# A three-step edge ring, earlier spreads, split logits and a reordered tail in a two-layer graph-attention kernel

## The edit

It has five parts. The edge tiles get a ring of three steps: the third step's tiles lie in four views of the arena that are free then. The spreads of the next group stand behind a group's second step instead of its third, and behind the `q` product or the value product of the next graph, which move from steps 3 and 7 to steps 1 and 5. The second group's sums go to `work0` instead of `acc[0]`, so that step 4 and step 8 wait for an older copy. The logits' second third goes to partitions 64 and up of `acc[1]`, ScalarE copies that half to SBUF, and VectorE adds the halves and takes the minimum in one instruction. In the tail `turn_sums` of the last tile stands ahead of the scores of pair 1, and on VectorE `divide` of the last tile ahead of their maxima; in the second norm the last tile's shift and normalisation stand ahead of the first tiles' copies. The two late gate sums move one step forward on VectorE.

```diff
-    ("k", 0): 2, ("k", 1): 3, ("k", 2): 5, ("q", 0): 1, ("q", 1): 4, ("q", 2): 0,
+    ("k", 0): 2, ("k", 1): 3, ("k", 2): 5, ("q", 0): 1, ("q", 1): 4, ("q", 2): 1,
...
-    ("fin", 0): 0, ("fin", 1): 0, ("fin", 2): 1, ("fin", 3): 1,
+    ("num", 1): 0, ("fin", 0): 0, ("fin", 1): 0, ("fin", 2): 1, ("fin", 3): 1,
...
-          + both("s", 0, 3) + [("fin", 2), ("v", 3)] + both("s", 1, 0) + [("fin", 3)])
+          + both("s", 0, 3) + [("fin", 2), ("v", 3), ("fin", 3)] + both("s", 1, 0))
...
+        spare = [view(at, N) for at in (20, 22, 24, 36)]
...
+        def edge_at(n, j):
+
+            return spare[j] if n % 3 == 2 else edge[:, n % 3 * HG + j]
...
             def last_edge(b, n):
-                if n >= 2:
-                    pool.wait_ge(agg_done, b * STEPS + n - 1)
+                if n >= 3:
+                    pool.wait_ge(agg_done, b * STEPS + n - 2)
...
             def sums_copy(b, g):
                 act.wait_ge(agg_done, b * STEPS + (g + 1) * TT)
-                nc.scalar.activation(numT[:, g], acc[0][:], ACT.Copy).then_inc(num_drained, 1)
+                if g == 1:
+                    mark_drained(nc.scalar.activation(numT[:, g], bank_of(b, "num", 1)[:], ACT.Copy), b, "num", 1)
+                else:
+                    nc.scalar.activation(numT[:, g], acc[0][:], ACT.Copy).then_inc(num_drained, 1)
...
                 adj_copy(b, 2)
+                norm2(b, 3)
+                adj_copy(b, 3)
                 turned_high(b, 1, 0)
                 turned_high(b, 1, 1)
-                norm2(b, 3)
-                adj_copy(b, 3)
                 turned_high(b, 1, 2)
...
+                act.wait_ge(logits_b_full, b + 1)
+                nc.scalar.activation(rows_b, acc[1][64:64 + ROWS], ACT.Copy).then_inc(logits_b_ready, 1)
...
-                    if n % TT == 0 and n > 0:
+                    if more and n == 4:
+                        qk_hi_copy(b + 1, 2, "q")
+                    if n % TT == 1 and n > 1:
                         sums_copy(b, n // TT - 1)
-                    if more:
-                        if n == 5:
-                            qk_hi_copy(b + 1, 2, "q")
-                        if n == 9:
-                            value(b + 1, 0)
+                    if more and n == 8:
+                        value(b + 1, 0)
...
             def edges(b, n):
-                    if j == 0 and n >= 2:
-                        dve.wait_ge(agg_done, b * STEPS + n - 1)
+                    if j == 0 and n >= 3:
+                        dve.wait_ge(agg_done, b * STEPS + n - 2)
...
+                shifts(b, 1, TT - 1)
                 turned_low(b, 1, 0)
-                shifts(b, 1, TT - 1)
                 turned_low(b, 1, 1)
...
                 dve.wait_ge(logits_full, b + 1)
+                dve.wait_ge(logits_b_ready, b + 1)
+                settle(dve)
...
-                rows = acc[1]
+                rows = rows_s
+                nc.vector.tensor_tensor_reduce(rows_s, acc[1][0:ROWS], rows_b, 1.0, 3.0e38, ALU.add, ALU.min,
+                                               dstat[0:ROWS, 1:2]).then_inc(dstat_step, 1)
+                dve.wait_ge(dstat_step, s0 + 1)
                 nc.vector.tensor_reduce(dstat[DROW:ROWS, 0:1], rows[DROW:ROWS], AX_X, ALU.max).then_inc(dstat_step, 1)
-                nc.vector.tensor_reduce(dstat[DROW:ROWS, 1:2], rows[DROW:ROWS], AX_X, ALU.min).then_inc(dstat_step, 1)
...
+                gate_sum(b, 2)
                 drained(dve, b, "uq", 0)
                 for n in range(STEPS):
                     edges(b, n)
-                    if n < 2:
-                        gate_sum(b, n + 2)
+                    if n == 0:
+                        gate_sum(b, 3)
...
-                    if more and t == TT - 1:
-                        maxima(b + 1, 1, 0)
                     inverse_den(b, t)
                     divide(b, t)
+                if more:
+                    maxima(b + 1, 1, 0)
...
             def logits(b, c):
-                ins = nc.tensor.matmul(acc[1][0:ROWS], wsd_f[:, c], th[:, c], start=(c == 0), stop=(c == FC - 1))
-                if c == FC - 1:
-                    ins.then_inc(logits_full, 1)
+                lo = 64 * (c % 2)
+                ins = nc.tensor.matmul(acc[1][lo:lo + ROWS], wsd_f[:, c], th[:, c], start=(c < 2), stop=(c > 0),
+                                       skip_group_check=True)
+                if c > 0:
+                    ins.then_inc((logits_b_full, logits_full)[c - 1], 1)
...
             def aggregate(b, n):
-                if c == 0 and g > 0:
-                    pe.wait_ge(num_drained, START + b * NG + g)
+                num = bank_of(b, "num", 1) if g == 1 else acc[0]
+                if c == 0 and g == 1:
+                    bank_free(pe, b, "num", 1)
+                if c == 0 and g == 2:
+                    pe.wait_ge(num_drained, START + b * 2 + 1)
...
                     aggregate(b, n)
-                    if n % TT == TT - 2 and n < STEPS - 2:
+                    if more and n == 1:
+                        query_key(b + 1, 2, "q")
+                    if more and n == 5:
+                        values(b + 1, 0)
+                    if n in (1, 5):
                         for j in SPREADS:
                             spread(b, n // TT + 1, j)
-                    if more:
-                        if n == 3:
-                            query_key(b + 1, 2, "q")
-                        if n == 7:
-                            values(b + 1, 0)
...
                 if more:
                     values(b + 1, 3)
+                turn_sums(b, 3)
+                if more:
                     scores(b + 1, 1, 0)
-                turn_sums(b, 3)
```

More of the change, by code:

```diff
@@ L90 @@
              ("feat", 0), ("feat", 1), ("feat", 2), ("tok", 0), ("tok", 1), ("tok", 2), ("tok", 3),
-             ("gate", 0), ("gate", 1), ("uq", 0), ("gate", 2), ("gate", 3), ("q", 2), ("v", 0)]
+             ("gate", 0), ("gate", 1), ("uq", 0), ("gate", 2), ("gate", 3), ("q", 2), ("num", 1), ("v", 0)]
           + both("s", 0, 0) + both("s", 0, 1) + [("v", 1), ("fin", 0)] + both("s", 0, 2) + [("v", 2), ("fin", 1)]
-          + both("s", 0, 3) + [("fin", 2), ("v", 3)] + both("s", 1, 0) + [("fin", 3)])
+          + both("s", 0, 3) + [("fin", 2), ("v", 3), ("fin", 3)] + both("s", 1, 0))
 START_UP = ([("norm1", t) for t in range(TT)]
@@ L208, in build @@
         r_full = view(30, N)[0:NH1]
+        rows_s = view(32, N)[0:ROWS]
+        rows_b = view(34, N)[0:ROWS]
         t_ring = view(38, 2, N)
@@ L259, in build @@
         th_ready = sem("th_ready")
+        logits_b_full = sem("logits_b_full")
+        logits_b_ready = sem("logits_b_ready")
         logits_full = sem("logits_full")
@@ L436, in last_edge @@
                 pool.wait_ge(max_ready, b * STEPS + n + 1)
-                if n >= 2:
-                    pool.wait_ge(agg_done, b * STEPS + n - 1)
-                nc.gpsimd.tensor_tensor(edge[:, (n * HG + HG - 1) % 8], t_ring[:, n % 2], adjT[:, n % TT],
+                if n >= 3:
+                    pool.wait_ge(agg_done, b * STEPS + n - 2)
+                nc.gpsimd.tensor_tensor(edge_at(n, HG - 1), t_ring[:, n % 2], adjT[:, n % TT],
                                         ALU.mult).then_inc(last_edge_ready, 1)
@@ L844, in edges @@
                         dve.wait_ge(r_spread, b * NH1 + g * HG + SPREADS.index(j) + 1)
-                    if j == 0 and n >= 2:
-                        dve.wait_ge(agg_done, b * STEPS + n - 1)
+                    if j == 0 and n >= 3:
+                        dve.wait_ge(agg_done, b * STEPS + n - 2)
                     q = DROW + g * HG + j
-                    nc.vector.scalar_tensor_tensor(out=edge[:, (n * HG + j) % 8], in0=score[j][:],
+                    nc.vector.scalar_tensor_tensor(out=edge_at(n, j), in0=score[j][:],
                                                    scalar=uqT[:, c, q:q + 1], in1=adjT[:, c],
@@ L924, in attention @@
                     turned_low(g + 1, 0, 2)
+                pT_copy(g, 1, 3)
+                if more:
                     turned_low(g + 1, 0, 3)
-                pT_copy(g, 1, 3)
                 if fin:
@@ L1146, in context @@
                 if p == 0 and c == 0:
-                    pe.wait_ge(num_drained, START + b * NG)
+                    pe.wait_ge(num_drained, START + b * 2)
                 if p == 2 and c == 0:
@@ L1206, in aggregate @@
                     pe.wait_ge(ctx_ready, (b + 1) * NPAIR)
-                if c == 0 and g > 0:
-                    pe.wait_ge(num_drained, START + b * NG + g)
+                num = bank_of(b, "num", 1) if g == 1 else acc[0]
[3 more added lines that the diff above has]
+                    pe.wait_ge(num_drained, START + b * 2 + 1)
                 for j in range(HG):
                     f = (g * HG + j) * DH1
-                    nc.tensor.matmul(acc[0][j * DH1:(j + 1) * DH1], h_tok[:, c, f:f + DH1],
```

(12 more changed lines are left out.)

## The computation

```python
def _L0_gnn_ref(seq_inputs, Wq, bq, Wk, bk, Wv, bv, Wf, bf, graph_mask):
    q, k, v = (_heads(seq_inputs @ W + b) for W, b in ((Wq, bq), (Wk, bk), (Wv, bv)))
    scores = jnp.einsum('bhqd,bhkd->bhqk', q, k) / np.sqrt(HEAD_SIZE)
    bias = jnp.where(graph_mask, 0.0, NEG)[:, None]
    probs = jax.nn.softmax(scores + bias, axis=-1)
    ctx = jnp.einsum('bhqk,bhkd->bhqd', probs, v)
    ...
    return ctx @ Wf + bf

def _L1_gnn_ref(feat_in, adj, W, b, w_src, w_dst, H_w, H_b):
    h = jnp.einsum('bnd,ade->bane', feat_in, W)
    th = jnp.tanh(h)
    attn = jnp.einsum('bane,aeo->bano', th, w_src) + jnp.swapaxes(jnp.einsum('bane,aeo->bano', th, w_dst), 2, 3)
    attn = jnp.where(attn >= 0, attn, LEAKY_ALPHA * attn)
    attn = jax.nn.softmax(jnp.where(~adj[:, None, :, :], -999.0, attn), axis=-1)
    feat_out = jnp.einsum('banm,bame->bane', attn, h) + b
    ...
    gate = jax.nn.sigmoid(feat_in @ H_w.T + H_b)
    return gate * jax.nn.elu(feat_out) + (1.0 - gate) * feat_in

h = jnp.maximum(_layernorm(x, axis=-1), 0.0)
x = x + _L0_gnn_ref(h, ..., adj)
h = jnp.maximum(_layernorm(x, axis=-1), 0.0)
x = x + _L1_gnn_ref(h, adj, ...)
```

## The kernel as it stood

| | kernel before |
|---|---|
| median of 3 runs | 1903.73 us |
| profiled execution, its own time | 1904.39 us |
| span of its profile | 1902.6 us |
| PE busy | 1778.2 us (93%) |
| DVE busy | 1347.1 us (71%) |
| ACT busy | 1101.0 us (58%) |
| POOL busy | 1034.6 us (54%) |
| chain that ended last | PE 65%, DVE 14%, issue 8%, ACT 6%, POOL 5% |
| granted TensorE clock, mean | 0.992 |

### One profiled run, no edit

One profiled execution on the slowest core, in us unless ns is written; L12 is line 12 of the kernel. 1 busy time (PEld: TensorE's weight loads), 2 busy tenths in 40 slices (PEclk: granted clock), 3 DMA queues, 4 the chain that ended last, 5 costly groups with the idle time before them and its releaser, 6 DMA issues.

```text
span 1902.6 us, 36049 instructions
## 1 busy us (share of the span) xinstructions
PE 1778.2 (93%) x10992; PEld 1073.8 (56%) x10992; DVE 1347.1 (71%) x3114; ACT 1101.0 (58%) x2215; POOL 1034.6 (54%) x1287
## 2 busy tenths in 40 slices
PE   6899999999999999999999999999999999999985
PEld 4565646557464564646657465574646646465561
DVE  4678577776767767677775777767677676776846
ACT  3566555665555656556665556655556565566643
POOL 4256464564556546465564645645565564654635
PEclk9899999999999999999999999999999999999998
DMA  4000100001010010100001010010100101000000
GB/s 147 18 17 11 46 6 33 22 8 41 6 50 6 12 37 6 50 6 29 21 13 42 6 33 22 12 38 6 50 6 12 37 6 50 6 17 18 9 9 17
DMA packets 38112, 46.43 MB, mean 24 GB/s; under 512 B 2624, under 2 KB 38080, under 8 KB 38080
## 3 DMA queue, kind: packets, MB, share of 16 engines
q1 hardware_dynamic: 38080, 46.03, 7.6%
HBM read 33.44 MB, written 12.58 MB: 24 GB/s over the span
## 4 chain that ended last, share of the span: by engine, by line
PE 65%; DVE 14%; issue 8%; ACT 6%; POOL 5%; DVEq 1%; DMA 0%; ACTq 0%; POOLq 0%
PE score L1073 13%; PE work L1073 13%; PE acc L1211 7%; PE acc L1156 7%; PE score L1130 7%; PE work L1141 6%; PE acc L1215 6%; DVE arena L848 4%; ACT arena L563 3%; PE acc L1175 2%; POOL arena L432 2%; POOL arena L439 2%; PE score L1196 2%; DVE stats L759 2%; DVE xres L829 2%
## 5 line engine op out<-in xcount | busy, mean ns | idle before, releaser
L848 DVE SCALAR_TENSOR_TENSOR arena<-score,uqT,adjT 128x512 f32<-128x512 f32 x576 | 392.4, 743 | 80.8 <-PE acc L1215 41.0
L405 POOL TENSOR_SCALAR arena<-arena,rinv 128x512 f32<-128x512 f32 x384 | 281.6, 751 | 209.4 <-DVE rinv L810 209.4
L563 ACT ACTIVATE arena<-sm,nmax 128x512 f32<-128x512 f32 x384 | 273.3, 713 | 148.4 <-DVE nmax L804 147.3
L439 POOL TENSOR_TENSOR arena<-arena,adjT 128x512 f32<-128x512 f32 x192 | 224.1, 1167 | 157.6 <-ACT arena L603 153.2
L804 DVE CUSTOM_DVE_ANT_0 sm<-score,mask 128x512 f32<-128x512 f32 x384 | 247.9, 686 | 76.5 <-PE score L1130 75.2
L1141 PEld LDWEIGHTS work<-ident_f,arena 128*128 128x128 f32 x1536 | 168.7, 141 | 146.5 <-DVE arena L814 77.6
L1141 PE MATMUL work<-ident_f,arena 128*128 128x128 f32 x1536 | 219.9, 281 | 25.1 <-DVE arena L859 18.5
L1211 PE MATMUL acc<-arena 128*32 128x512 f32 x1536 | 203.8, 602 | 39.6 <-DVE arena L848 21.6
L1156 PE MATMUL acc<-arena,v_tok 128*64 128x512 f32 x768 | 199.8, 613 | 6.2 <-DVE arena L814 6.2
L600 ACT ACTIVATE arena<-score,nqT 128x512 f32<-128x512 f32 x192 | 130.1, 678 | 122.8 <-PE score L1196 92.6
L1215 PE MATMUL acc<-arena,u_den 128*3 128x512 f32 x1536 | 200.9, 592 | 0.0
(11 more groups left out here) (163 smaller groups left out, 3915.3 us busy)
## 6 DMA issues: line engine op xcount, KB each, us to landing
x_in<-in_x SPq DMA_DIRECT2D x16, 768.0 KB, 4.7
xb<-in_x SPq DMA_DIRECT2D x16, 768.0 KB, 4.5
out_x<-xres SPq DMA_DIRECT2D x64, 192.0 KB, 1.9
adj_u<-in_adj SPq DMA_DIRECT2D x16, 256.0 KB, 2.8
arena<-in_wk SPq DMA_DIRECT2D x1, 576.0 KB, 5.9
arena<-in_wq SPq DMA_DIRECT2D x1, 576.0 KB, 6.9
arena<-in_wv SPq DMA_DIRECT2D x1, 576.0 KB, 8.0
arena<-in_wf SPq DMA_DIRECT2D x1, 576.0 KB, 8.8
```

The lines of the kernel that those rows point to most:

```text
L405: nc.gpsimd.tensor_scalar(pr, pr, rinv[:, p, t, i:i + 1], 1.0, ALU.mult, ALU.mult).then_inc(probs_ready, 1)
L439: nc.gpsimd.tensor_tensor(edge[:, (n * HG + HG - 1) % 8], t_ring[:, n % 2], adjT[:, n % TT], ALU.mult).then_inc(last_edge_ready, 1)
L563: nc.scalar.activation(probs[p % 2 * 2 + i][:, t], sm[:, n % NSM], ACT.Exp, scale=-1.0, bias=nmax[:, p, t, i:i + 1], accum_out=rsum[:, p, ...
L848: nc.vector.scalar_tensor_tensor(out=edge[:, (n * HG + j) % 8], in0=score[j][:], scalar=uqT[:, c, q:q + 1], in1=adjT[:, c], op0=ALU.max, o ...
```

## On the chip

The kernel now needs 4.6% less time.

The kernel after the change takes 1814.99 us (median of 4 runs, 1814.55 to 1815.52) against 1903.3 us before, a ratio of 0.9536 with a 95% interval of 0.952 to 0.9553. The profiled execution's span is 1812.7 us; TensorE's mean granted clock is 0.99 in both.

The account below looks back on a forecast made before the run. TensorE, busy for 93% of the span, was taken to bound the kernel. 25 + 14 + 11 + 8 = 58 us, with small gaps 62 us, off 1903.7 us gave 1842 us, range 1822 to 1872 us.

Parts of the forecast that it names:

- its four pieces: Whole kernel: gains of 25 us (edge steps), 14 us (logits), 11 us (tail) and 8 us (second norm), summing to 58 us.
- the 4 us added for small gaps: TensorE's issue: small gaps closing beside the waits may add some, taking the 58 us to 62 us.
- those three waits: Edge steps: TensorE's waits at each group's third step vanish, 1.55 us a graph, 25 us in 16 graphs.
- The tail: Attention's start: reordering takes most of the 18.5 us division wait, but turning the last tile now waits; 11 us gained.
- The second norm: Second norm: its 11.9 us wait loses about 8 us, since the copies moved back may arrive last.
- The logits: Logits products, 2.77 us for three: two side by side save a third, 0.9 us a graph, 14 us in all.
- The way in which it could have become slower: Edge steps: early spreads stall TensorE about 1.5 us once or twice a graph, ending near 1925 us; slower given 0.06.

## Afterwards

### Why the prediction was right in its mechanism and wrong in its size

The main cause of the 88.3 us is that TensorE, which was busy for 93% of the time, hardly waits for VectorE's edge tiles any more: 21.6 us of such waits were listed before, 5.9 us after. The ring of three steps and the early spreads together, without the rest, took 39.5 us away (1903.75 to 1864.28 us). They bring far more as a pair than one by one: with the ring alone the kernel took 1883.84 us, 19.9 us less, and with the early spreads alone 1912.16 us, 8.4 us more. The early spreads let VectorE go from one group to the next without a stop; with a ring of two it then stands idle for 2.99 us, because the slot that it needs is freed only by TensorE's aggregate, and TensorE waits for it at the first step of the next group. With the ring alone it still stops at the late spread.

That the kernel would be faster, that TensorE's waits are what counts, and that VectorE would run through the group's end while TensorE has a product of the next graph was right. The forecast of 1842 us missed by 27 us: three of its four pieces were too small, a fifth had no term, and the 4 us added for small gaps do not make up for that. The step that failed is the price of a wait. The forecast took it from the idle time that the profile lists, which counts from the end of the matmul before, and the profile only models that end. An aggregate has two halves of eight matmuls, for the sums and for the denominators. Here are the three waits in the kernel before, an edge step, the tail's and the second norm's, and under them the tail's and the norm's transposes in the kernel after:

```profile
1064.24 1.04 PE L1211 MATMUL acc<-arena 128*32 128x512 f32 x8
1065.10 1.04 PE L1215 MATMUL acc<-arena,u_den 128*3 128x512 f32 x8
1066.69 1.06 PE L1211 MATMUL acc<-arena 128*32 128x512 f32 x8 [0.55 <-DVE arena L848]
...
977.27 0.80 PE L1141 MATMUL work<-ident_f,arena 128*128 128x128 f32 x4
979.30 0.67 PE L1141 MATMUL work<-ident_f,arena 128*128 128x128 f32 x4 [1.23 <-DVE arena L859]
...
1027.76 0.49 PE L1088 MATMUL score<-ident_f,hn 128*128 128x128 f32 x3
1028.86 0.55 PE L1088 MATMUL score<-ident_f,hn 128*128 128x128 f32 x3 [0.61 <-ACT hn L533]
1029.34 0.50 PE L1073 MATMUL score<-hT_hi,wq_hi 128*128 128x512 f32 x1
...
1042.13 1.09 PE L1161 MATMUL work<-ident_f,arena 128*128 128x128 f32 x8
...
980.87 0.82 PE L1108 MATMUL score<-ident_f,hn 128*128 128x128 f32 x6
981.48 0.50 PE L1093 MATMUL score<-hT_hi,wq_hi 128*128 128x512 f32 x1
```

- **The edge steps**: what failed is "those three waits sum to 1.55 us a graph, 25 us". With this part alone 39.5 us went. A half aggregate is shown with 1.04 us, but in a row without waits the next one starts 0.86 us after it (1064.24 to 1065.10 us). So the third step of the second group should have started at 1065.10 + 0.86 = 1065.96 us; it started at 1066.69 us, 0.73 us late, where 0.55 us is listed. The three together were 0.73, 0.73 and 0.66 us late, 2.12 us. Some 0.6 us a graph more is in fewer changes between kinds of work, now that product and spread stand side by side: to the next start the spread takes 1.02 us instead of 1.12, the q product 2.21 instead of 2.30, the value product 1.69 instead of 1.78, and two of the changes away from an aggregate are gone. The forecast said that these would cost the same as before. About 0.2 us is lost again at the second and the eleventh aggregate, which leaves roughly the 2.58 us a graph.
- **The tail** (the last tile's sums and division ahead of the next scores): 11 us were counted, and with this order put back the kernel took 1832.16 us, 17.2 us more. It is the same mistake: the attention's second transpose was listed with 1.23 us of idle time and was 1.53 us late (979.30 us, where in a row without waits it starts about 0.50 us after the first, at 977.77 us); the new order's own price, about 0.5 us, is no larger than was feared.
- **The second norm** (the last tile normalised ahead of the copies): 8 us were counted, and with the old order back the kernel took 1827.20 us, 12.2 us more. The same mistake again: 0.61 us was listed, but from the start of the last transposes to the next product it was 1.58 us and is now 0.61 us, 0.97 us less. The feature products wait a little instead and take back 0.24 us of it, near what the forecast had taken off, so that the logits start 0.73 us earlier.
- **The attention**: nothing was counted. The change also puts VectorE's copy of a turned tile ahead of a lower half that is not needed so soon, a moved line that the list of five parts doesn't name, and 7.0 us came back when that one copy was put back (1821.97 us). The wait that it removes stood in the profile before, 6.2 us in 14 graphs at the context product. The forecast passed over these lines of the diff.
- **The logits**: 14 us were forecast, and by the starts the stretch lost 0.86 us a graph, 13.8 us in 16. No run tried it by itself.

The four pieces that runs measured sum to 39.5 + 12.2 + 17.2 + 7.0 = 75.9 us. That leaves 12.4 of the 88.3 us for the logits and for the gate sums, close to the 13.8 us by the starts, so there is hardly any overlap between the pieces. The way in which it could have become slower, a stall of TensorE behind the early spreads, was a true one: it is what happened with the ring of two, where the kernel took 1912.16 us. With the ring of three it isn't there; 0.6 us in the whole run is listed for the spreads' waits.

The Trainium skill says in "Perfetto Trace Analysis", section "Identifying the Most-Contended Engine", that matmul busy time is no good measure of how close a kernel is to its roofline, because pipelined instructions look smaller in the trace. This case bears out the warning but not the direction: here the shown times look larger, since an instruction shown as 1.04 us is followed after 0.86 us, and so the waits look smaller, 1.55 us instead of 2.12 us in the edge steps.

### What to carry to other kernels

Where TensorE bounds the kernel, a wait's price is how late the next matmul starts against the same place in a row without waits, not the idle time that stands beside it. When two engines hand tiles to each other through a ring, an earlier start of the producer may pay only with a slot more, as it did here: test the two together, since each alone can bring half or even lose. Go through every moved line of a diff and look up whether one of the profile's recurring short waits ends at it; 0.4 us in each graph made 7.0 us here.

### What the runs showed of the hardware

Two products with 44 output partitions each, one at partition 0 and one at partition 64 of the same PSUM bank, ran side by side: the three logits products took 1.91 us instead of 2.77 us. The time shown for one instruction hardly changed (604 ns against 598 ns in the mean); what changed is that two of them now start within 0.01 us of each other, where before each started 0.43 us or more after the last. The Trainium skill's "TensorE: Matmul & The Clock Gate", section "Why this matters for your kernels", says that small outputs placed at different column groups run at the same time; this trace agrees with two groups.

A change between an aggregate, with outputs 32 and 3 partitions wide, and a product over all 128 partitions costs TensorE about 0.1 us here even where no wait is listed: the second half of an aggregate is followed after 0.86 us by another aggregate, but after 0.97 to 1.00 us by the q product or by a spread. The rows don't show why.
